# Down projection of an octonion layer: three component pairs through a shared product

### Which function is being tuned?

```python
# x: (32, 32, 512) -> 1024 tokens of 512; L0_ffn: (gate, up) -> silu(gate) * up -> down
def ternary_dequant(W):
    scale = jnp.mean(jnp.abs(W))
    return scale * jnp.clip(jnp.round(W / scale), -1.0, 1.0)       # by its value
def oct_ternary_linear(xp, W):            # xp: (..., 8, d), W: (8, out, d)
    M = jnp.einsum('jik,jod->koid', S_OCT, ternary_dequant(W))     # S_OCT: signs, k = j xor i
    return jnp.einsum('...id,koid->...ko', xp, M)
...
h = silu(oct_ternary_linear(xp, w_gate)) * oct_ternary_linear(xp, w_up)   # 8 components of 170
x = x + oct_ternary_linear(h, w_down)                                     # 8 components of 64
x = x + moe(cond_mix(x))                  # 32 experts 512x512, each token takes its best two
```

### Which lines change?

Components are taken in pairs, in the order 2, 3, 1, 0, in the gate and up stage and in the down stage. For the first three pairs the down projection is the sum of one shared product (the sum of the pair's two hidden chunks times one weight, 256 columns, into its own bank `BT`) and one product for each member (256 columns, the strided outputs it belongs to, into `DN`). The shared product is added to both outputs of each pair of outputs. The three chunks of the last rows and the fourth pair stay at 512 columns.

GpSimd makes the new weight tables and adds the pair's hidden values, ScalarE and VectorE split the sum in two parts, VectorE adds the shared result to `acc`. The residual `acc` is loaded in two halves, the second after the fourth down tile; `eb` (expert biases) shares memory with `bd` and is loaded after the last store of `y`.

```diff
+PAIR_ORDER = (2, 3, 1, 0)
+SUMMED = 3
 def tile_of(a, y, bp):
-    return tuple(pair_terms(a, 2 * bp + s)[1 + y][0] for s in range(2))
+    return tuple(pair_terms(PAIR_ORDER[a], 2 * bp + s)[1 + y][0] for s in range(2))
...
+        def outputs_of(i, bank_):
+            b, e = PAIR_ORDER[i // 2], i % 2
+            outs = single_terms(b, e)[0]
+            whole = bank_[:]
+            return bass.AP(whole.tensor, whole.offset + OUT8 * outs[0],
+                           [whole.ap[0], [OUT8 * (outs[2] - outs[0]), 2], [OUT8 * (outs[1] - outs[0]), 2], [1, OUT8]])
...
-            sp.dma_start(eb[:], a["eb"]).then_inc(eb_in, 16)
...
-                for apart in (1, 0):
+                for apart in range(2):
...
-            sp.dma_start(acc[:], a["x"].rearrange("(j p) d -> p j d", p=P)).then_inc(acc_in, 16)
+            x_rows = a["x"].rearrange("(j p) d -> p j d", p=P)
+            sp.dma_start(acc[:, 0:TPH], x_rows[:, 0:TPH]).then_inc(acc_in, 16)
...
+                if j == TPH - 1:
+                    sp.wait_ge(d_mm, TPH)
+                    sp.dma_start(acc[:, TPH:NT], x_rows[:, TPH:NT]).then_inc(acc_in, 16)
...
+            sp.dma_start(eb[:], a["eb"]).then_inc(eb_in, 16)
             sp.wait_ge(recs_out, 2 * NT * 16)
...
+            def add_hidden(half, pair):
+                pool.wait_ge(h_done, HC * half + RC + 2 * pair + 2)
+                if half == 0 and pair == 0:
+                    pool.wait_ge(md_done, DOWN_OPS)
+                nc.gpsimd.tensor_tensor(hid_added[half][pair][:], htmp[:, 0], htmp[:, 1], ALU.add).then_inc(csum_done, 1)
...
-            for i in range(OCT):
-                down_main(i)
+            down_tables()
+            for pair in range(SUMMED):
+                add_hidden(0, pair)
...
+            for pair in range(SUMMED):
+                add_hidden(1, pair)
             for j in range(TPH):
                 keep_record(j)
...
+            def hid_sum_hi(half, pair):
+                act.wait_ge(csum_done, hid_sums_added(half, pair))
+                nc.scalar.activation(hid_sum(half, pair)[:, 0], hid_added[half][pair][:], ACT.Copy).then_inc(sums_hi, 1)
...
             def hidden(n):
...
+                pair = (n % HC - RC) // 2 - 1
+                if 0 <= pair < SUMMED:
+                    dve.wait_ge(csum_done, hid_sums_added(n // HC, pair))
...
+            def hid_sum_lo(half, pair):
+                dve.wait_ge(sums_hi, hid_sums_split(half, pair))
+                low_part = hid_sum(half, pair)[:, 1]
+                nc.vector.tensor_tensor(low_part, hid_added[half][pair][:], hid_sum(half, pair)[:, 0].bitcast(F32), ALU.subtract).then_inc(sums_lo, 1)
+
+            def add_summed(j):
+                if j % TPH == 0:
+                    dve.wait_ge(acc_in, 16 * (j // TPH + 1))
+                dve.wait_ge(k_mm, TRIOS * (j // TPH + 1) + j + 1)
+                to = acc[:, j].rearrange("p (a y d) -> p a y d", y=2, d=OUT8)
+                for y in range(2):
+                    ins = nc.vector.scalar_tensor_tensor(to[:, :, y], BT[:, 0:PAIR_OUT].rearrange("p (a d) -> p a d", d=OUT8), sud[:, 0:1], to[:, :, y], ALU.mult, ALU.add)
+                ins.then_inc(acc_done, 1)
...
+            def summed(j):
+                half, t = divmod(j, TPH)
+                if t == 0:
+                    pe.wait_ge(silu_done, HC * (half + 1))
+                    pe.wait_ge(sums_lo, hid_sums_split(half, SUMMED - 1))
+                else:
+                    pe.wait_ge(acc_done, 2 * j - 1)
+                if t >= 2:
+                    pe.wait_ge(yt_done, j - 1)
+                for s in range(SUMMED):
+                    for part in range(2):
+                        v = mm(BT[:, 0:PAIR_OUT], hid_sum(half, s)[:, part, P * t:P * (t + 1)], md_both[:, s], start=(s == 0 and part == 0), stop=(s == SUMMED - 1 and part == 1))
                 v.then_inc(k_mm, 1)
...
             def down(j):
...
+                    i = c - RC
+                    if 0 <= i < 2 * SUMMED:
+                        to, of = outputs_of(i, DN[j % 2]), md_each[:, i].rearrange("p (x y d) -> p x y d", x=2, y=2)
+                    else:
+                        to, of = DN[j % 2][:], md[:, c if i < 0 else c - 2 * SUMMED]
                     for part in range(2):
-                        v = mm(DN[j % 2][:], hid[:, t, part, c], md[:, c], start=(c == 0 and part == 0), stop=(c == HC - 1 and part == 1))
+                        v = mm(to, hid[:, t, part, c], of, start=(c == 0 and part == 0), stop=(c == HC - 1 and part == 1))
                     if c == HC - 1:
                         v.then_inc(d_mm, 1)
+                    if c == (0 if t else RC + 1):
+                        summed(j)
```

More of the change, by code:

```diff
@@ L79 @@
 DOWN_MAIN = OCT * OUT8
+PAIR_ORDER = (2, 3, 1, 0)
+SUMMED = 3
+KEPT_APART = OCT - 2 * SUMMED
+PAIR_OUT = NPAIR * OUT8
+DOWN_OPS = 2 + 2 * SUMMED + SUMMED * NPAIR + 2 * KEPT_APART
 CHUNKS = TOK // P
@@ L122, in tile_of, with single_terms @@
 def tile_of(a, y, bp):
-    return tuple(pair_terms(a, 2 * bp + s)[1 + y][0] for s in range(2))
+    return tuple(pair_terms(PAIR_ORDER[a], 2 * bp + s)[1 + y][0] for s in range(2))
+def single_terms(b, e):
+    outs, signs, kinds = [], [], []
+    for a in range(NPAIR):
+        for y, (of, terms) in enumerate(pair_terms(a, b)[1:]):
+            if of == e:
+                p_ = 2 * (a ^ b)
+                outs.append(2 * a + y)
+                signs.append(terms[p_ + 1])
+                kinds.append(int(terms[p_ + 1] == terms[p_]))
+    assert len(set(kinds)) == 1 and outs[0] + outs[3] == outs[1] + outs[2]
+    return outs, signs, kinds[0]
 def pairs(rank, pos, n):
@@ L309, in build_adaln_ffn @@
         tables = Cursor(region(TABLES), TABLES)
-        rest_tab = [tables.put(f"rest{m}", [P, R, RC, P], F32R) for m in range(2)]
         tk = tables.put("tk", [P, NPAIR, 2, 2, MAIN], F32R)
@@ L314, in build_adaln_ffn @@
         sums = tables.put("sums", [P, 2, 2, HALF], F32R)
+        r_rest = tables.at
+        rest_tab = [tables.put(f"rest{m}", [P, R, RC, P], F32R) for m in range(2)]
         r_h = region(2 * HC * HALF * 4)
         hid = put("hid", [P, TPH, 2, HC, P], F32R, r_h)
-        r_md = region(HC * D * 4)
-        md = put("md", [P, HC, D], F32R, r_md)
+        MD = (RC + KEPT_APART) * D * 4 + 3 * SUMMED * PAIR_OUT * 4 + 2 * HALF * 4
+        r_md = region(MD)
+        down = Cursor(r_md, MD)
+        md = down.put("md", [P, RC + KEPT_APART, D], F32R)
+        md_both = down.put("md_both", [P, SUMMED, PAIR_OUT], F32R)
+        md_each = down.put("md_each", [P, 2 * SUMMED, PAIR_OUT], F32R)
+        combined = put("combined", [P, 2, PAIR_OUT], BF16, down.at)
+        hid_sum_last = down.put("hid_sum_last", [P, 2, HALF], F32R)
         r_acc = region(NT * D * 4)
@@ L321, in build_adaln_ffn @@
         plain = (put("plain0", [P, R, 2, HALF], F32R, r_acc), put("plain1", [P, R, 2, HALF], F32R, r_w))
+        hid_sums_at, hid_added = [], []
+        for half, at in enumerate((r_acc + TPH * D * 4, r_rest)):
+            hid_sums_at.append(put(f"hid_sums{half}", [P, SUMMED - 1, 2, HALF], F32R, at))
+            hid_added.append([put(f"hid_added{half}{pair}", [P, HALF], F32, (at + 2 * pair * HALF * 4 if pair < SUMMED - 1 else r_md + MD - 2 * HALF * 4) + HALF * 4)
+                              for pair in range(SUMMED)])
         r_t = region(4 * D * 4)
@@ L389, in build_adaln_ffn @@
         again = ex.put("again", [P, HOT], F32)
-        ex = Cursor(r_h, 2 * HC * HALF * 4 + HC * D * 4)
+        ex = Cursor(r_h, 2 * HC * HALF * 4 + MD)
         wbuf += [put(f"wbuf{MIDDLE}", [P, DC, D], F32, r_t)]
@@ L403, in build_adaln_ffn @@
         rec = rec.bitcast(I32).rearrange("p (j k w) -> p j k w", k=2, w=4)
-        eb = own("eb", [P, D], F32)
-        bd = own("bd", [P, NT, P], F32)
+        r_bd = region(NT * P * 4)
+        bd = put("bd", [P, NT, P], F32, r_bd)
+        eb = put("eb", [P, D], F32, r_bd)
         amat = own("amat", [P, NT, E], BF16)
@@ L529, in main, with hid_sum, conv_sums_made, pair_sums_made @@
             return of.rearrange("p (r c o) -> p r c o", r=R, o=OB)[:, :, 0:MC]
+        def hid_sum(half, pair):
+            return hid_sums_at[half][:, pair] if pair < SUMMED - 1 else hid_sum_last[:]
+        def conv_sums_made(i):
+            return i + (SUMMED if i > TPH else 0)
+        def pair_sums_made(i):
+            return i + (SUMMED if i > 2 else 0)
+        def hid_sums_added(half, pair):
+            return TPH * (half + 1) + SUMMED * half + pair + 1
+        def hid_sums_split(half, pair):
+            return 2 * (half + 1) + SUMMED * half + pair + 1
+        def outputs_of(i, bank_):
[4 more added lines that the diff above has]
+                           [whole.ap[0], [OUT8 * (outs[2] - outs[0]), 2], [OUT8 * (outs[1] - outs[0]), 2], [1, OUT8]])
         def conv_slot(i):
@@ L762, in conv_sum, with down_tables @@
```

(98 more changed lines are left out.)

### What did one profiled run look like?

One profiled execution on the slowest core, in us unless ns is written; L12 is line 12 of the kernel. 1 busy time (PEld: TensorE's weight loads), 2 busy tenths in 40 slices (PEclk: granted clock), 3 DMA queues, 4 the chain that ended last, 5 costly groups with the idle time before them and its releaser, 6 DMA issues.

```text
span 270.6 us, 4864 instructions
## 1 busy us (share of the span) xinstructions
PE 261.6 (97%) x1719; PEld 157.1 (58%) x1719; DVE 138.0 (51%) x388; ACT 83.9 (31%) x146; POOL 97.5 (36%) x100
## 2 busy tenths in 40 slices
PE   7989999999999999999999989999999999999993
PEld 3467666786786678878877764332334333332581
DVE  2474837764735673378823444422664321352596
ACT  1277367651322215465611112212111121122300
POOL 0997970000400000001730474437754443222471
PEclk9999999999999999999999999999999999999998
DMA  7955676999207466619299999236999999995995
GB/s 262 405 212 204 196 210 190 324 346 303 80 0 271 134 199 204 205 51 394 71 381 410 414 383 390 62 102 208 368 400 424 415 418 416 420 398 214 343 399 190
DMA packets 24824, 74.50 MB, mean 275 GB/s; under 512 B 5707, under 2 KB 7531, under 8 KB 20448
## 3 DMA queue, kind: packets, MB, share of 16 engines
q1 hardware_dynamic: 19888, 63.83, 63.7%
q0 software_dynamic: 3472, 7.81, 7.8%
q10 hardware_dynamic: 1440, 2.56, 2.5%
HBM read 63.23 MB, written 17.66 MB: 299 GB/s over the span
## 4 chain that ended last, share of the span: by engine, by line
PE 65%; DMA 17%; DVE 7%; issue 3%; POOL 3%; ACT 2%; SPq 1%; DVEq 0%; POOLq 0%
PE bank L1770 20%; PE bank L1654 8%; DMA wbuf<-in_w 7%; PE bank L1820 7%; PE bank L1568 6%; PE bank L1639 5%; PE bank L1743 3%; POOL slots L794 3%; DMA yg<-y_tab,recs 3%; DMA recs<-slots 3%; PE bank L1919 3%; PE bank L1460 3%; DMA xp_first<-in_xp 3%; DMA slots<-kept,sid 2%; PE bank L1674 2%
## 5 line engine op out<-in xcount | busy, mean ns | idle before, releaser
L1770 PE MATMUL bank<-wbuf,xT 128*32 128x512 f32 (+1 forms) x432 | 74.2, 598 | 0.2 <-DMA wbuf<-in_w 0.2
L1820 PE MATMUL bank<-md,hid 128*128 128x512 f32 x176 | 50.1, 418 | 0.0
L1770 PEld LDWEIGHTS bank<-wbuf,xT 128*32 128x32 f32 (+1 forms) x432 | 20.0, 122 | 37.8 <-issue 36.8
L794 POOL DMA_INDIRECT slots<-kept,sid x16 | 16.4, 1026 | 63.8 <-DVE sid L1194 60.2
L1230 DVE COPY xT<-bank 128x512 f32<-128x512 f32 x20 | 13.8, 692 | 45.9 <-PE bank L1743 45.8
L1820 PEld LDWEIGHTS bank<-md,hid 128*128 128x128 f32 x176 | 31.2, 189 | 8.7 <-issue 3.7
L1020 ACT ACTIVATE res<-bank,recs 128x512 f32<-128x512 f32 x20 | 13.8, 688 | 69.5 <-PE bank L1770 69.5
L1654 PE MATMUL bank<-by_pair,ty 128*128 128x512 f32 x128 | 32.1, 395 | 0.0
L801 POOL DMA_INDIRECT yg<-y_tab,recs x20 | 20.4, 1022 | 23.2 <-DMA recs<-slots 18.0
L809 POOL DMA_INDIRECT r_tab<-res,recs x17 | 17.2, 1013 | 28.8 <-ACT res L1020 27.0
L1654 PEld LDWEIGHTS bank<-by_pair,ty 128*128 128x128 f32 x128 | 23.5, 188 | 5.4 <-issue 0.6
(11 more groups left out here) (212 smaller groups left out, 318.0 us busy)
## 6 DMA issues: line engine op xcount, KB each, us to landing
wbuf<-in_w SPq DMA_DIRECT2D x32, 1024.0 KB, 12.1
by_pair<-y_tab SPq DMA_DIRECT2D x64, 128.0 KB, 2.8
y_tab<-plain SPq DMA_DIRECT2D x16, 256.0 KB, 3.0
r_tab<-in_zero SPq DMA_DIRECT2D x1, 4096.0 KB, 23.3
wbuf<-r_tab SPq DMA_DIRECT2D x8, 512.0 KB, 8.0
acc<-in_x SPq DMA_DIRECT2D x1, 2048.0 KB, 9.1
y_tab<-yv SPq DMA_DIRECT2D x8, 256.0 KB, 4.3
out<-acc ACTq DMA_DIRECT2D x8, 256.0 KB, 3.3
```

Source lines behind the costliest of these rows:

```text
L794: pool.indirect_dma_start(out=slots, out_offset=bass.IndirectOffsetOnAxis(ap=sid[:, j, k:k + 1], axis=0), in_=rec[:, j, k], in_offset=None ...
L1770: v = mm(RS[t % 2][p0:p0 + w], xT[x_slot(t)][:, c, p0:p0 + w], wbuf[buffer(r)][:, c], start=(c == 0), stop=(c == DC - 1))
L1820: v = mm(DN[j % 2][:], hid[:, t, part, c], md[:, c], start=(c == 0 and part == 0), stop=(c == HC - 1 and part == 1))
```

### How fast was the old version?

| what | value |
|---|---|
| median of three runs | 272.74 us |
| profiled execution | 272.41 us (span 270.6 us) |
| TensorE busy, whole span | 97% |
| VectorE, ScalarE, GpSimd busy | 51%, 31%, 36% |
| TensorE, 60 to 90 us (three down tiles and late convolution) | 29.46 of 30 us |
| VectorE, 60 to 90 us | 16.52 of 30 us |
| GpSimd addition of 256 columns (line 762) | 0.738 us |
| granted TensorE clock | 1.00 nearly throughout |

### What happened to the run time?

The edit cost 1.5% of the run time.

The changed kernel takes 275.87 us (median of four runs, 275.55 to 276.65) where the kernel before takes 272.48 us (median of four): a ratio of 1.0148, 95% interval 1.0111 to 1.0184. It is slower by about 1.5%, outside the predicted range. The profiled execution took 276.65 us, with a span of 274.6 us.

The account below looks back on a forecast made before the run. The prediction took TensorE to bound the kernel nearly everywhere the change acts. A gather about 1 us earlier plus 0.4 us from the last down tile made 1.4 us in all, giving 271.3 us, range 268.9 to 273.9.

Parts of the forecast that it names:

- The columns saved: TensorE's down-stage token tiles: fewer product columns take a tile from 4.97 to 4.42 us, 2.2 us saved per half.
- The records' delay: Second half, GpSimd: three additions ahead of the records start them about 3.8 us later relative to TensorE.
- The gather: Second down stage: the gathered rows TensorE waits 1.08 us for were taken to land about 1 us earlier.
- The reason I gave: Records' reload before the gather: eight weight loads ahead start 2.2 us earlier, so part of its 7.29 us should shrink.
- The step that failed is the last: After the last down tile: later products pass on 1.4 us, from the gather's 1 us and 0.4 us of that tile.
- The opposite way I named: Second half: reload no shorter, records late in full, VectorE's additions stretch the pair stage; about 274.2 us, slower given 0.24.

### Why was the prediction wrong?

The main cause: the change makes TensorE reach the last `y` tile 4.4 us earlier and makes the store of the sixth `y` tile land 3.3 us later, at 165.5 us, behind 3 MB of expert weights that SyncE had issued before it. The last `y` eviction needs that store's buffer, so TensorE stood idle for 4.06 us, and then worked for about 9 us at a granted clock of 0.50 (1.2 GHz), which cost another 4.0 us. Together they took 8.2 us where the change had won 4.34, and the later work stayed 3.9 us behind. With the one store issued ahead of the three weights, and all else of the change kept, both losses were gone and the kernel took 271.22 us in place of 275.87 (ratios to the kernel before of 0.9971 and 1.0148).

- **The columns saved were sized well.** I had 0.12 us for a product of 256 columns and 2.2 us for the first half. Six shared products pass in 0.71 us (0.118 each, 137.21 to 137.92 us), eight of the members' in 1.03 us (0.129 each), and the second half's pair stage began 2.45 us earlier.
- **The records' delay was mis-sized.** By my sums GpSimd would begin the records 1.6 us later than before (3.8 - 2.2) and issue the last 0.8 us later; they began 3.00 us later and the last came 3.02 us later (136.70 to 139.72 us). The third pair's hidden values, which the addition ahead of the records waits for, were ready only 1.26 us earlier than before (128.02 against 129.28 us) and not 2.2, the addition ended at 129.74 us, and the eight records took the same 9.8 us as before. I had not traced further what a late record holds up: SyncE reloads the records before it issues two `y` stores and three weights, so those came late in the same way.
- **The gather was mis-sized.** I called the second half's gain mostly hidden, by a gather landing only 1 us earlier, and counted on 1.4 us in all. It was issued at 150.09 us, 1.6 us earlier, and landed in 3.9 us in place of 7.47, so 5.2 us earlier. The reason I gave held, a reload of the records that queues less behind the eight weights: its six loads landed in 1.8 to 2.9 us in place of 4.8 to 7.3. A second reason I did not see: while SyncE waited for the late records it issued no weights, and the DMA engines were only 0.23 busy from 147 to 151 us, where they were at 1.04 before; TensorE's wait of 1.08 us for it was gone, and the first expert product stood 4.34 us earlier, three times what I had counted on.
- **The step that failed is the last: that the later products would pass the gain of 1.4 us on.** I followed the chain only to the gather and took all behind it as moved. What lay behind it held a dependency, the last `y` eviction on the sixth tile's store, that had 2.9 us of slack in the kernel before and so showed in no row of waits; in its place stood 4.06 us of idle time and 4.0 us of low clock. By these times TensorE's lead of 4.4 us alone uses that slack up; no run shows the lead by itself. The late records add to it and are not shown to be a cause by themselves: put alone into the kernel before, they changed nothing beyond the interval (ratio 1.0013, 0.9976 to 1.0049). With the third sum on VectorE in the changed kernel the records were reloaded 3.68 us earlier and the loss was gone too (272.44 us, ratio 0.9968), but the store still landed at 164.2 us: TensorE waited 2.40 us for the gather instead and so came late to it.
- **The opposite way I named was not the one that came.** I had 274.2 us by late records, a reload no shorter than before and a stretched pair stage. The reload was shorter; the pair stage did stretch, by 0.75 us (22.92 to 23.67 us from its first product to the first down product), but the time went on SyncE's order and on the clock, of which I had said nothing.

The clock's part was shown by itself. With 34 idle products in the wait, the same transposes came at 166.79 us, the clock stayed at 1.00, and the work that had taken 8.73 us took 4.76. The whole kernel took 274.12 us in place of 275.87, so that not all of these 4 us reached its end. The Trainium skill, "TensorE: Matmul & The Clock Gate", section "What's actually happening", says that the throttled state is the default and that activity releases it; this trace agrees, with 0.50 after 4.06 us of idleness and 1.00 with that time filled.

The store's part too: it landed in 11.9 us behind the three weights, 1.1 us after the last of them (164.4 us), and in 2.3 us ahead of them. The Trainium skill, "DMA: Bandwidth & Descriptors", section "Queues, rings and completion order", says that each DMA engine takes the descriptors of one ring in their order, and SyncE has one row of rings; the 11.9 and the 2.3 us agree with that.

Even without the wait the change is worth little here. In the kernel with the store ahead, TensorE led by 4.17 us at the second expert tile (166.99 against 171.16 us), but at the end it waited 3.03 us for the last expert's weights (0.19 us in the kernel before), with the DMA engines fully busy from 200 to 242 us. Some 1.3 us were left (271.22 to 272.55), and their interval, 0.9938 to 1.0004, just includes no change.

### What carries over to other kernels?

When a stage gets faster, list what the next stages need from other queues, with the slack that each wait has today, and not only the waits that already show: here 2.9 us of slack met a consumer that came 4.4 us earlier and a store that landed 3.3 us later. Put a small store that frees a buffer ahead of bulk prefetches on the same issuing engine, since behind them it pays for their bytes (11.9 us here in place of 2.3); where its landing had slack, in the kernel before, the same move changed nothing beyond the interval (ratio 1.0013). Count an idle time of TensorE at more than its length when it is long enough for the clock to fall: here 4.06 us of idleness cost 8 us.

### What did the runs show of the hardware?

- A 256 KB store took 2.3 us to land when issued ahead of three 1 MB loads, with the DMA engines 0.15 busy from 147 to 151 us, and 11.9 us when issued behind them.
- The low clock outlasted its cause: TensorE was fully busy from 167 us on, and 1.00 came back at about 175 us. In the kernel with the third sum on VectorE a wait of 2.40 us was followed by 0.60 and 0.55 for 4 us.
- VectorE's subtractions grew beside GpSimd's additions. The pair of them at 115.13 us took 2.39 us while GpSimd added (115.28 to 116.97 us), and the pair at 123.42 us, with no addition beside it, 1.28 us:

```profile
115.13 2.39 DVE L1256 TENSOR_TENSOR hid<-htmp,hid 128x512 fp32r<-128x512 f32 x2
...
123.42 1.28 DVE L1256 TENSOR_TENSOR hid<-htmp,hid 128x512 fp32r<-128x512 f32 x2
```
